# Sixteen attention heads: VectorE's queries and keys go ahead of attention tiles, two norms share one chain of roots, and the prologue and the last two turns get a new order

## The diff under test

In the turn, VectorE no longer runs one root chain for the norms of head n+1's first half and another for the back norm of head n-1. The sums of both lie side by side in one tile and go through one chain of ten small instructions, behind attention(n, 2). The queries of the first half come ahead of the values, and the keys of the first half ahead of attention(n, 3). The queries of the second half come ahead of attention(n, 6), and their low part ahead of attention(n, 7). In turn 14 (`m and not l`) and turn 15 TensorE's order changes as well; the prologue changes on ScalarE and VectorE, and in the last turn VectorE runs the gates ahead of more of the weight splits.

```diff
@@ TensorE, turn(n)
             if m:
                 project(n + 1, 7)
-            if b:
+            if b and m:
                 turn_gates(pe, n - 1, 0)
             similar(n, 5)
-            if b:
+            if b and m:
                 turn_gates(pe, n - 1, 1)
             aggregate(n, 3)
+            if m and not l:
+                similar(n, 6)
+                aggregate(n, 4)
+                similar(n, 7)
+                aggregate(n, 5)
+                aggregate(n, 6)
+                turn_queries(n + 1, 1)
+                similar(n + 1, 0)
+                turn_keys(n + 1, 1)
+                aggregate(n, 7)
+                similar(n + 1, 1)
+                return
             similar(n, 6)
+            if not m:
+                turn_gates(pe, n - 1, 0)
             aggregate(n, 4)
...
             similar(n, 7)
+            if not m:
+                turn_gates(pe, n - 1, 1)
...
@@ ScalarE, prologue
         read(0, 7)
+        keys_hi(0, 0)
         weights_hi(1)
+        queries_hi(0, 0)
         squares(0, 1)
-        keys_hi(0, 0)
-        queries_hi(0, 0)
...
@@ VectorE, the norms cut into sums, roots and norms
+        def half_sums(n, h):
             dve.wait_ge(s_sq, 2 * n + h + 1)
-            dve.tensor_reduce(ss[h][:], squares_of, AX.X, ALU.add).then_inc(s_red, 1)
+            four = sums[:, of_half].rearrange("p (t c) -> p t c", c=4)
+            dve.tensor_reduce(four, squares_of, AX.X, ALU.add).then_inc(s_red, 1)
             dve.wait_ge(s_red, 2 * n + h + 1)
-            link(dve.tensor_tensor(ss[h][:, :, 2], ss[h][:, :, 2], ss[h][:, :, 3], ALU.add))
+            link(dve.tensor_tensor(four[:, :, 2], four[:, :, 2], four[:, :, 3], ALU.add))
+
+        def back_sums(n):
+            dve.wait_ge(s_bsq, 2 * n + 2)
+            link(dve.tensor_reduce(sums[:, of_back], by_token, AX.X, ALU.add))
+
+        def roots(lo, up):
+            rsqrt(link, dve, root[:, lo:up], sums[:, lo:up], tmp[:, lo:up])
+
+        def half_norms(n, h):
             y = rn[n % 2][:, h * HALF:(h + 1) * HALF, :]
-            rsqrt(link, dve, y, ss[h][:], tmp4[:])
-            link(dve.tensor_scalar(y, y, 1 / NORM_EPS, None, ALU.min))
+            link(dve.tensor_scalar(y, root[:, of_half].rearrange("p (t c) -> p t c", c=4), 1 / NORM_EPS, None, ALU.min))
             dve.tensor_scalar(y[:, :, 1], y[:, :, 1], scal[:, 0, n:n + 1], None, ALU.mult).then_inc(s_rn, 1)
+
+        def back_norms(n):
+            dve.tensor_tensor(e_n[:], sums[:, of_back], root[:, of_back], ALU.mult).then_inc(s_back, 1)
+            link(dve.tensor_scalar(e_rn[:], root[:, of_back], 1 / NORM_EPS, None, ALU.min))
@@ VectorE, turn(n)
             attention(n, 1)
-            if m:
-                norms(n + 1, 0)
+            half_sums(n + 1, 0)
             attention(n, 2)
             if b:
                 back_sums(n - 1)
-            if m:
-                values_lo(n + 1, 0)
-                queries(n + 1, 0)
+                roots(0, 4 * HALF + NT)
+                back_norms(n - 1)
+            else:
+                roots(0, 4 * HALF)
+            half_norms(n + 1, 0)
+            queries(n + 1, 0)
+            values_lo(n + 1, 0)
+            keys_lo(n + 1, 0)
             attention(n, 3)
-            if m:
-                keys_lo(n + 1, 0)
-            if m:
-                queries_lo(n + 1, 0)
+            queries_lo(n + 1, 0)
             if b:
                 gates(n - 1)
             attention(n, 4)
...
             attention(n, 5)
-            if m:
-                norms(n + 1, 1)
+            half_sums(n + 1, 1)
+            roots(0, 4 * HALF)
+            half_norms(n + 1, 1)
+            queries(n + 1, 1)
             attention(n, 6)
-            if m:
-                queries(n + 1, 1)
+            queries_lo(n + 1, 1)
             attention(n, 7)
-            if m:
-                queries_lo(n + 1, 1)
-                values_lo(n + 1, 1)
-                attention(n + 1, 0)
-                keys_lo(n + 1, 1)
+            values_lo(n + 1, 1)
+            attention(n + 1, 0)
+            keys_lo(n + 1, 1)
@@ VectorE, last_turn
             attention(n, 2)
             back_sums(n - 1)
+            roots(4 * HALF, 4 * HALF + NT)
+            back_norms(n - 1)
             wo.split_lo(dve, 1)
+            attention(n, 3)
+            gates(n - 1)
             wo.split_lo(dve, 2)
-            attention(n, 3)
+            attention(n, 4)
             wo.split_lo(dve, 3)
-            gates(n - 1)
-            attention(n, 4)
-            wo.split_lo(dve, 4)
             out(n - 1, 0)
+            attention(n, 5)
             out(n - 1, 1)
-            attention(n, 5)
...
@@ VectorE, prologue
-        enter.xt_lo(dve, 4)
-        enter.xt_lo(dve, 5)
-        norms(0, 0)
-        enter.xt_lo(dve, 6)
-        enter.xt_lo(dve, 7)
-        values_lo(0, 0)
+        for t in range(HALF, NT):
+            enter.xt_lo(dve, t)
+        half_sums(0, 0)
+        roots(0, 4 * HALF)
+        half_norms(0, 0)
         queries(0, 0)
         weights_lo(1)
-        norms(0, 1)
         keys_lo(0, 0)
         queries_lo(0, 0)
         keys_lo(0, 1)
+        values_lo(0, 0)
+        half_sums(0, 1)
+        roots(0, 4 * HALF)
+        half_norms(0, 1)
+        queries(0, 1)
         values_lo(0, 1)
-        queries(0, 1)
         queries_lo(0, 1)
         attention(0, 0)
```

More of the change, by code:

```diff
@@ L611, in layer0_heads @@
     agg_t = agg_ps[:].rearrange("p t d -> p (t d)")
-    ss = [st.sb(f"ss{h}", [P, HALF, 4]) for h in range(2)]
     rn = [st.sb(f"rn{e}", [P, NT, 4]) for e in range(2)]
-    tmp4 = st.sb("tmp4", [P, HALF, 4])
-    e_ss, e_rn, e_n, e_tn, e_tmp = (st.sb(f"e{i}", [P, NT]) for i in range(5))
+    sums, root, tmp = (st.sb(x, [P, 4 * HALF + NT]) for x in ("sums", "root", "tmp"))
+    e_rn, e_n, e_tn = (st.sb(f"e{i}", [P, NT]) for i in range(3))
     s_wraw, s_whi, s_wlo = st.sem("wraw"), st.sem("whi"), st.sem("wlo")
@@ L1087, in weights_lo @@
             dve.tensor_tensor(w[1][:], (w_raw if n else K["w_raw"])[:], w[0][:].bitcast(F32), ALU.subtract).then_inc(s_wlo, 1)
-        def norms(n, h):
+        of_half, of_back = slice(0, 4 * HALF), slice(4 * HALF, 4 * HALF + NT)
+        def half_sums(n, h):
             dve.wait_ge(s_sq, 2 * n + h + 1)
-            dve.tensor_reduce(ss[h][:], squares_of, AX.X, ALU.add).then_inc(s_red, 1)
+            four = sums[:, of_half].rearrange("p (t c) -> p t c", c=4)
+            dve.tensor_reduce(four, squares_of, AX.X, ALU.add).then_inc(s_red, 1)
             dve.wait_ge(s_red, 2 * n + h + 1)
-            link(dve.tensor_tensor(ss[h][:, :, 2], ss[h][:, :, 2], ss[h][:, :, 3], ALU.add))
+            link(dve.tensor_tensor(four[:, :, 2], four[:, :, 2], four[:, :, 3], ALU.add))
[5 more added lines that the diff above has]
+        def half_norms(n, h):
             y = rn[n % 2][:, h * HALF:(h + 1) * HALF, :]
-            rsqrt(link, dve, y, ss[h][:], tmp4[:])
-            link(dve.tensor_scalar(y, y, 1 / NORM_EPS, None, ALU.min))
+            link(dve.tensor_scalar(y, root[:, of_half].rearrange("p (t c) -> p t c", c=4), 1 / NORM_EPS, None, ALU.min))
             dve.tensor_scalar(y[:, :, 1], y[:, :, 1], scal[:, 0, n:n + 1], None, ALU.mult).then_inc(s_rn, 1)
+        def back_norms(n):
+            dve.tensor_tensor(e_n[:], sums[:, of_back], root[:, of_back], ALU.mult).then_inc(s_back, 1)
+            link(dve.tensor_scalar(e_rn[:], root[:, of_back], 1 / NORM_EPS, None, ALU.min))
         def queries(n, h):
@@ L1140, in attention @@
                                      op0=ALU.mult, op1=ALU.subtract).then_inc(s_attn, 1)
[L1142 to L1147, removed]
         def gates(n):
@@ L1212, in last_turn @@
             back_sums(n - 1)
+            roots(4 * HALF, 4 * HALF + NT)
+            back_norms(n - 1)
             wo.split_lo(dve, 1)
+            attention(n, 3)
+            gates(n - 1)
             wo.split_lo(dve, 2)
-            attention(n, 3)
+            attention(n, 4)
             wo.split_lo(dve, 3)
-            gates(n - 1)
-            attention(n, 4)
-            wo.split_lo(dve, 4)
             out(n - 1, 0)
+            attention(n, 5)
             out(n - 1, 1)
-            attention(n, 5)
-            wo.split_lo(dve, 5)
-            wo.split_lo(dve, 6)
+            for k in range(4, 6):
+                wo.split_lo(dve, k)
             attention(n, 6)
-            wo.split_lo(dve, 7)
-            wo.split_lo(dve, 8)
+            for k in range(6, 9):
+                wo.split_lo(dve, k)
             attention(n, 7)
@@ L1266, in vector @@
         back_sums(LAST)
+        roots(4 * HALF, 4 * HALF + NT)
+        back_norms(LAST)
         out0.split_lo(dve, 1, 1)
```

## What the kernel has to compute

```python
qg = _split_heads(tokens @ Wqg)
kv = _split_heads(tokens @ Wkv)
queries, gates = (qg[..., :DK], qg[..., DK:])      # DK 64, DV 128, H 16
keys, values = (kv[..., :DK], kv[..., DK:])
queries, keys, values = (l2norm(queries), l2norm(keys), l2norm(values))
sim = jnp.einsum('bhid,bhjd->bhij', queries, keys)
r = 1.0 / (jnp.exp(ls_iaw) + 1.0)[None, :, None, None]
attn = jnp.square(jax.nn.relu(1.0 - r * (1.0 - sim)))
aggr = jnp.einsum('bhij,bhjd->bhid', attn, values)
out = tanh_norm(aggr) * jnp.tanh(jax.nn.silu(gates))
out = out * jnp.exp(ls_hws)[None, :, None, None]
...
return out @ Wo
```

## Baseline

| | before |
|---|---|
| time, median of 3 runs | 1282.66 us (1282.12 to 1283.7) |
| profiled execution: its own time, its span | 1282.74 us, 1280.8 us |
| TensorE matmul busy | 1160.9 us (91%) |
| VectorE busy | 903.1 us (71%) |
| ScalarE busy | 709.6 us (55%) |
| cores 0 and 1: span and granted clock | 1264.2 us at 0.970; 1255.7 us at 0.977 |
| cores 2 to 7: span and granted clock | 1277.6 to 1280.8 us at 0.946 to 0.948 |

### Its profile

The page is one execution under the profiler, slowest core; times in us unless marked ns, Lnnn a source line. Parts: engine busy times, 40 slices in busy tenths (PEclk is TensorE's granted clock), DMA queues, the critical chain, the costliest instruction groups (busy, mean ns, idle before and its releaser), DMA issues.

```text
span 1280.8 us, 16268 instructions; the slowest of 8 cores (1255.7 to 1280.8 us)
## 1 busy us (share of the span) xinstructions
PE 1160.9 (91%) x5886; PEld 942.2 (74%) x5886; DVE 903.1 (71%) x1996; ACT 709.6 (55%) x999; POOL 34.5 (3%) x86
## 2 busy tenths in 40 slices
PE   4699999999999999999997889999999987999796
PEld 3688788887888788878885478888888776432485
DVE  4457898888888888888887855575665874575345
ACT  3567777777777776777675612332222421666333
POOL 0000000000000000000000000000000003200000
PEclk9899999999999999999998877888999988899889
DMA  4000000000000000000002202134432121000232
GB/s 116 25 5 22 25 26 2 25 26 25 15 11 25 26 25 1 26 26 25 1 1 74 75 17 58 50 91 102 108 86 62 58 58 43 1 17 1 58 94 71
DMA packets 54271, 51.28 MB, mean 40 GB/s; under 512 B 11952, under 2 KB 41008, under 8 KB 54192
## 3 DMA queue, kind: packets, MB, share of 16 engines
q1 hardware_dynamic: 54192, 50.25, 14.0%
HBM read 47.62 MB, written 2.62 MB: 39 GB/s over the span
## 4 chain that ended last, share of the span: by engine, by line
PE 54%; DVE 28%; ACT 9%; issue 8%; SPq 1%; DMA 0%; DVEq 0%; ACTq 0%
PE heads_sim L360 10%; PE heads_fill L679 9%; DVE heads_a_lo L1139 6%; PE heads_fill L1425 5%; PE heads_agg_ps L1425 5%; DVE heads_a_hi L1138 4%; PE heads_fill L1884 4%; DVE heads_ss L1092 3%; ACT heads_aff L897 2%; ACT heads_w L834 2%; DVE heads_q_two L1103 2%; PE heads_agg_ps L1907 2%; PE heads_sim L709 2%; ACT heads_aff L891 2%; PE heads_sim L710 1%
## 5 line engine op out<-in xcount | busy, mean ns | idle before, releaser
L679 PE MATMUL heads_fill<-heads_w,xT_hi 128*128 128x384 f32 x1024 | 268.2, 343 | 12.1 <-DVE heads_k_hl L1115 9.7
L679 PEld LDWEIGHTS heads_fill<-heads_w,xT_hi 128*128 128x128 f32 x1024 | 186.0, 190 | 25.6 <-DVE heads_k_hl L1115 16.2
L679 PE MATMUL heads_fill<-heads_w,xT_lo 128*128 128x384 f32 x512 | 173.2, 338 | 0.0
L1139 DVE SCALAR_TENSOR_TENSOR heads_a_lo<-heads_aff,heads_rn,heads_a_hi 128x1024 fp32r<-128x1024 f32 x120 | 154.1, 1284 | 4.3
L891 ACT ACTIVATE heads_aff<-heads_sim,scal,heads_rn 128x1024 f32<-128x1024 f32 x120 | 144.8, 1206 | 18.0 <-PE heads_sim L710 18.0
L1138 DVE TENSOR_SCALAR heads_a_hi<-heads_aff,heads_rn 128x1024 fp32r<-128x1024 f32 x120 | 90.0, 750 | 79.2 <-ACT heads_aff L897 62.7
L840 ACT ACTIVATE heads_qkvg<-heads_fill 128x384 f32<-128x384 f32 x128 | 62.6, 489 | 117.4 <-PE heads_fill L679 117.4
L897 ACT ACTIVATE heads_aff<-heads_aff 128x1024 f32<-128x1024 f32 x120 | 126.9, 1057 | 1.0
L709 PE MATMUL heads_sim<-heads_q,heads_k_hl 128*128 128x512 f32 x256 | 108.8, 425 | 1.5 <-DVE heads_q L1109 1.5
L360 PE MATMUL heads_sim<-out_wo,out_lhs 128*128 128x512 f32 x384 | 104.9, 440 | 4.7 <-DVE out_lhs L451 4.7
L710 PE MATMUL heads_sim<-heads_q,heads_k_hl 128*128 128x512 f32 x256 | 101.6, 397 | 0.0
(11 more groups left out here) (268 smaller groups left out, 2086.3 us busy)
## 6 DMA issues: line engine op xcount, KB each, us to landing
heads_w_raw<-in_Wkv SPq DMA_DIRECT2D x15, 384.0 KB, 4.3
gu_raw_gu<-in_gu_words SPq DMA_DIRECT2D x11, 512.0 KB, 5.1
out_wo_raw<-in_Wo SPq DMA_DIRECT2D x16, 256.0 KB, 5.4
heads_w_raw<-in_Wqg SPq DMA_DIRECT2D x15, 256.0 KB, 3.7
gu_sc_gu<-in_gu_scales SPq DMA_DIRECT2D x11, 256.0 KB, 5.1
gu_raw_down<-in_down_words SPq DMA_DIRECT2D x11, 256.0 KB, 3.1
layer_raw_w<-in_gate SPq DMA_DIRECT2D x11, 256.0 KB, 3.2
layer_raw_w<-in_up SPq DMA_DIRECT2D x11, 256.0 KB, 3.9
```

The costliest lines, as they stand in the source:

```text
L679: mm = pe.matmul(out, xT[i][:, k, t * P:(t + 1) * P], w[j][:, k, :], start=(k == 0 and (i, j) == PAIRS[0]), stop=(k == KD - 1 and (i, j) = ...
L1139: dve.scalar_tensor_tensor(out=a_lo[j % 2][:], in0=aff[j % 2][:], scalar=by, in1=a_hi[j % 2][:].bitcast(F32), op0=ALU.mult, op1=ALU.subtra ...
```

## Timing with the edit

The edit saved 2.5% of the run time.

| | before | after |
|---|---|---|
| time, median | 1282.78 us | 1251.87 us |
| ratio of the times, 95% interval | | 0.9753 (0.973 to 0.9775) |
| profiled execution: its time, its span | 1282.74, 1280.8 us | 1242.44, 1240.4 us |
| VectorE busy, instructions | 903.1 us, 1996 | 881.8 us, 1856 |
| granted TensorE clock, mean of the slowest core | 0.946 | 0.973 |

The change is faster by 2.5%, about 31 us, and the forecast was 1254 us. In some executions of every kernel the cores of one die show a lower clock and the time is 2 to 7% longer: the ratios are taken without these, the medians with them, and where single times are named they are of the others.

A forecast was written before the change was run, and what follows sets the result against it. It took TensorE to bound the sixteen head turns. -17.5 us over 13 turns, -2.5 in turn 0, -5 in the prologue and -4 in the last turns sum to -29 us: 1254 us, range 1244 to 1267.

The forecast's parts named there:

- the ten saved links of the root chain: VectorE, each turn: the merged chain takes about 2.1 us off, but not where TensorE waits longest; later a rival, no chance given.
- the early keys: Each turn, at the projection needing the first half's key bank: they clear TensorE's 0.65 us wait; later a rival, no chance given.
- both terms: Each of 13 turns: -1.75 us for the second queries' wait, +0.4 us for gates made later by the half norms.
- the wait for the second queries: TensorE before the second query transposes, each turn: the whole 1.6 us goes, as q_two is written ahead of attention(6).
- the 0.65 us wait at the key bank: TensorE before the projection that needs the first half's key bank, each turn: cleared by early keys, but not all kept.
- Turn 0 and the prologue: Turn 0 has no gates and gains 2.5 us; in the prologue early keys and earlier xt_lo give -5 us.
- The last two turns: End of the heads: gates ahead of three weight splits and their transposes back by two places, taken as -4 us.
- the 4.82 us wait: TensorE in the last turns: said to become only partly a wait for attention(6); within the -4 us term.
- the gates' 4.12 us: TensorE's wait in the last turns, countered by earlier gates and later gate transposes; within the -4 us term.
- The forecast's way to a slower kernel: Late half norms hold the gates 2 us in 13 turns, last turns lose 3 us: about 1286 us, slower 0.06.

## Afterwards

### Why the prediction was right, and where its terms were off

**The main cause.** The change gained because VectorE writes the second half's queries ahead of attention(6). Before, TensorE stood 1.6 us in each turn in front of the transposes of those queries, while VectorE spent 2.0 us on an attention tile that TensorE did not need yet. With that move alone (the queries ahead of attention(6), their low part ahead of attention(7)), in the kernel before, the turn fell from 42.06 to 40.19 us and the kernel took 1239.3 instead of 1267.68 us (ratio 0.9778). With that move undone, in the changed kernel, the turn was 42.34 us and the ratio to the kernel before 0.9992. Neither the ten saved links of the root chain nor the early keys are the cause.

**The turn: right in mechanism, with both terms a little small.** The prediction counted 1.75 us off for the wait for the second queries and 0.4 us on, because the half norms move from a pause of VectorE into the stretch that ends with the gates: -1.35 us. Its sum gives no credit for the 0.65 us wait at the key bank, since TensorE, there sooner, now waits for the gates, and that was right: with the early keys and separate chains the turn was only 0.08 us shorter than with the early queries alone. The turn measured 42.06 - 40.83 = 1.23 us less. The queries' move by itself gave 1.87 us, and the rest of the change took 0.64 us of it back. The new wait was where it was forecast, at the gate transposes (1.3 us). The stretch from the back sums to the gates is 0.64 us longer than with separate chains, not 0.4: the links run over 24 elements instead of 8, which adds 0.15 us. With the chain split and the half norms back in the pause, the turn was 40.11 us and the heads 9.8 us shorter (682.44 against 692.23). So the shared chain takes away more than a quarter of what the heads could gain.

**Turn 0 and the prologue: right in direction, sized low.** Forecast were -2.5 and -5 us; the traces show -4.2 us (47.78 to 43.59) and -5.8 us (53.74 to 47.92). With the new prologue alone the heads were 6.7 us shorter, so the loop does not absorb it; with the early queries alone turn 0 was 3.4 us shorter.

**The last two turns: wrong.** The prediction took -4 us from earlier gates and later gate transposes. The stretch from turn 14's back transposes to the output projection measured 69.92 us after and 69.20 before: +0.7 us. The same code of these turns took 69.20 us in one trace and 70.11 us in another (with the new prologue alone), so what is sure is that the 4 us did not come. The step that failed is that the 4.82 us wait would only in part become a wait for attention(6): the whole of it did. In turn 14 TensorE now takes aggregate(6), which needs attention(6), ahead of the queries' transposes, and waits 4.95 us there. This works against the queries' move: VectorE has written them ahead of attention(6), then stands 4.50 us in front of their low part until they have been transposed, and attention(7) comes late. The back transposes behind it wait 2.68 instead of 1.11 us. In turn 15 the gates' 4.12 us gave way to waits for attention tiles, the largest 1.46 us, and that turn did gain. With the old order of these two turns and everything else kept, turn 14 took 39.5 instead of 43.7 us, turn 15 28.2 instead of 26.2, and both together 67.68 us, 2.2 us less.

**The sum: near by luck, as two errors cancel.** Work alone is 25.2 us of heads and 26 us of time (1242.31 against 1268.2 us, ratio 0.979), where the forecast was 29 us. The first comparison, 1251.87 against 1282.78 us, shows 31 us, so the last turns' missing gain was made up by something that no term of the prediction spoke of. In that comparison six of eight cores of the kernel before, in its profiled execution, had a granted clock of 0.81 from 790 to 820 us, in code that the change does not touch, and all eight of the changed kernel had 1.00 in the same stretch of the code (764 to 794 us). Among the first comparison's executions of the changed kernel, some cores show a mean clock near 0.95 and spans of 1242 to 1253 us, others 0.97 to 0.985 and 1229 to 1243 us, so the clock takes part in both medians: the kernel before took 15 us less when it was measured again, the changed one 10 us less. What decides which core gets it was not found. The old last turns, with waits of 4.82 and 3.71 us, ran beside 1.00 on all eight cores when the kernel before was given the new prologue alone, so they did not bring it on there.

The forecast's way to a slower kernel, the gates late by 2 us and the last turns by 3, did not come about: the gates are late by 0.64 us. It was also priced wrongly. By the forecast's own terms it is 0.25 us more in each of 13 turns and 3 us in the last two, less 2.5 us in turn 0 and 5 us in the prologue: 1.3 us faster than before, about 1281 us and not 1286.

### What to carry to other kernels

When one engine waits for a small result, look at what its producer runs just ahead of it: moving the 0.69 us instruction ahead of 2.0 us of work that nobody needs yet, and its low part with it, gained more by itself (30.2 us of the heads) than the whole change (25.2 us). Saving instructions on an engine that has a pause can cost time, as here 0.72 us in each turn (40.83 against 40.11 us), if what remains moves out of the pause into the chain that others wait for. A reordering that removes a named wait is worth its length only if what comes next does not wait for the same engine: the key bank's 0.65 us came back at the gates. And when two engines are reordered at once, their orders must agree: here VectorE put the queries ahead of attention(6), while in turn 14 TensorE put aggregate(6) ahead of the queries.
